# Gated attention block and ternary feed-forward on 8 cores: the last rows of the Gram stage and the first group of v and gate in another order, s moved from the output weights to v times gate, w1 loads from SyncE's queue

**Profile.** The page is one execution under the profiler, slowest core; times in us unless marked ns, Lnnn a source line. Parts: engine busy times, 40 slices in busy tenths (PEclk is TensorE's granted clock), DMA queues, the critical chain, the costliest instruction groups (busy, mean ns, idle before and its releaser), DMA issues.

```text
span 2149.7 us, 27205 instructions; the slowest of 8 cores (2141.7 to 2149.7 us)
## 1 busy us (share of the span) xinstructions
PE 2087.7 (97%) x10274; PEld 976.5 (45%) x10274; DVE 717.0 (33%) x996; ACT 632.3 (29%) x985; POOL 446.4 (21%) x255
## 2 busy tenths in 40 slices
PE   4899999999889999999999999999999999999999
PEld 1444444555434444444444444444444444444444
DVE  3444413357746665665665430000000000000001
ACT  2344423676542131231221322121212130303030
POOL 2466630000495135144142220000000000000000
PEclk9999999999999999999999999999999999999999
DMA  8123222786764564565554393202020202020101
GB/s 188 60 89 108 89 79 88 221 237 153 149 211 150 154 210 133 157 200 151 168 176 147 115 316 119 79 20 78 18 81 8 91 1 98 1 96 3 59 1 40
DMA packets 73839, 244.12 MB, mean 114 GB/s; under 512 B 8432, under 2 KB 8560, under 8 KB 69360
## 3 DMA queue, kind: packets, MB, share of 16 engines
q1 hardware_dynamic: 63216, 221.40, 32.7%
q0 software_dynamic: 5888, 12.59, 3.9%
q10 hardware_dynamic: 4608, 8.39, 1.3%
HBM read 187.83 MB, written 67.11 MB: 119 GB/s over the span
## 4 chain that ended last, share of the span: by engine, by line
PE 90%; DVE 2%; issue 2%; DMA 2%; ACTq 2%; ACT 1%; POOL 0%; SPq 0%; DVEq 0%; POOLq 0%
PE psum L603 21%; PE psum L585 20%; PE psum L548 19%; PE psum L451 10%; PE psum L568 9%; PE psum L489 9%; ACTq L685 2%; DMA xin<-x 1%; PE psum L534 1%; PE psum L445 1%; DMA wabs<-w 1%; PE psum L438 1%; DVE simrow L793 1%; DVE simrow L790 0%; DVE simrow L785 0%
## 5 line engine op out<-in xcount | busy, mean ns | idle before, releaser
L548 PE MATMUL psum<-nTr,whid 128*128 128x512 bf16 x2048 | 449.2, 381 | 8.6 <-ACT v L673 7.4
L585 PE MATMUL psum<-yTr,w1s 128*128 128x512 bf16 x2048 | 445.3, 380 | 4.2 <-ACT h L699 4.2
L603 PE MATMUL psum<-w2s,h 128*128 128x512 bf16 x2048 | 443.3, 379 | 0.0
L699 ACT ACTIVATE h<-psum,pp_sb 128x512 bf16<-128x512 f32 x256 | 175.6, 687 | 650.3 <-PE psum L585 650.3
L934 DVE TENSOR_TENSOR xr<-psum,xr 128x512 f32<-128x512 f32 x64 | 44.3, 692 | 826.0 <-PE psum L603 826.0
L585 PEld LDWEIGHTS psum<-yTr,w1s 128*128 128x128 bf16 x2048 | 200.7, 98 | 246.5 <-issue 6.6
L548 PEld LDWEIGHTS psum<-nTr,whid 128*128 128x128 bf16 x2048 | 199.8, 98 | 248.1 <-issue 14.5
L603 PEld LDWEIGHTS psum<-w2s,h 128*128 128x128 bf16 x2048 | 200.4, 98 | 241.6
L489 PE MATMUL psum<-qk 128*128 128x512 bf16 (+3 forms) x1280 | 242.2, 350 | 1.8 <-DVE gsb L777 0.9
L451 PE MATMUL psum<-wqk_sb,nTw 128*128 128x512 bf16 x1024 | 231.2, 385 | 0.0
L568 PE MATMUL psum<-wout,A 128*128 128x512 bf16 x1024 | 223.7, 379 | 0.0
(11 more groups left out here) (73 smaller groups left out, 1069.2 us busy)
## 6 DMA issues: line engine op xcount, KB each, us to landing
wabs<-w SPq DMA_DIRECT2D x64, 512.0 KB, 6.1
qin<-w SPq DMA_DIRECT2D x64, 512.0 KB, 4.0
xin<-x SPq DMA_DIRECT2D x32, 512.0 KB, 3.6
xr<-x SPq DMA_DIRECT2D x32, 512.0 KB, 7.2
x_h<-xr SPq DMA_DIRECT2D x32, 512.0 KB, 3.7
xr<-x_h SPq DMA_DIRECT2D x32, 512.0 KB, 3.4
out<-xr SPq DMA_DIRECT2D x31, 512.0 KB, 2.7
nT_h<-nTw SPq DMA_DIRECT2D x8, 1024.0 KB, 6.1
```

The source lines that it names most:

```text
L548: mm = e.matmul(bank(ug % 4), whid[u][:, c * 128:(c + 1) * 128], nTr[g % 2][:, c * 512:(c + 1) * 512], start=(c == 0), stop=(c == 7))
L585: mm = e.matmul(bank(uf % 4), w1s[j][:, c * 128:(c + 1) * 128], yTr[g % 2][:, c * 512:(c + 1) * 512], start=(c == 0), stop=(c == 7))
L603: mm = e.matmul(bank(4 + uo % 3), h1[j][:, rows(i)], w2s[j][:, n * 512:(n + 1) * 512], start=(j == 0), stop=(j == 31))
L699: e.activation(out=h1[j], in_=bank(uf % 4), func=AF.Gelu, bias=fb1[:, j:j + 1]).then_inc(a_g, 1)
```

**Starting point.**

- time, median of 3 runs: 2153.35 us (2151.4 to 2249.48)
- profiled execution: 2151.24 us
- its span on the slowest core (others from 2141.7): 2149.7 us
- TensorE matmuls busy: 2087.7 us (97%)
- VectorE busy: 717.0 us (33%)
- ScalarE busy: 632.3 us (29%)
- GpSimd busy: 446.4 us (21%)
- chain that ended last, share of TensorE: 90%
- Gram stage, TensorE: 296.7 to 565.5 us
- first group of v and gate, TensorE: 566.7 to 633.1 us
- first feed-forward group starts: 1255.4 us

**Task.**

```python
normed = (x - mu) * rsqrt(var + eps) * ln_g + ln_b
v, gate = split(silu(normed @ W_hidden + b_hidden))      # 2 x 2048
qk = silu(normed @ W_qk + b_qk)                          # 2048
q, k = qk * g0 + b0, qk * g1 + b1
sim = einsum('id,iD->dD', q, k) / seq_len                # 2048 x 2048
s = sum(softmax(sim, -1), -1)                            # one number for each column of v
attn = ((v * s) * gate) @ W_out + b_out
n = layernorm(x); x1 = x + n + attn(n)   # attn adds its own input; y = layernorm(x1)
h = gelu(y @ ternary(W1).T + b1)
out = x1 + h @ ternary(W2).T + b2
# ternary(w) = clip(round(w / mean|w|), -1, 1)
```

**Change tried.** In the Gram stage, TensorE runs the mirrors of the finished blocks (those of rows below 4 times `lowest`) ahead of the wait for the newest copy, and no longer at the end of the row. VectorE evicts row r before it takes the reciprocal of row r - 1, and takes the reciprocal of row 12 before it evicts row 15; ScalarE's `rowsum(12)` comes ahead of the first group. In the first group the three passes of `post` for rows 13, 14 and 15 are spread over the steps jj = 0 to 8, one in each, where they had stood three together at jj = 0, 3 and 6; exponentials move from jj = 2, 5, 8 to 3, 6, 9, row sums from jj = 0, 3, 6, 9 to 5, 8, 11.

The output weights are no longer read as float32 and scaled by s on GpSimd (16 operations); GpSimd's queue loads them straight into bf16, all 16 of them after its loads of whid. VectorE multiplies s into v times gate instead: the tensor_tensor of A becomes a scalar_tensor_tensor, in all eight groups. The loads of x 4 and 5 and of the first two chunks to quantize come first on SyncE's queue after row 15.

The 32 loads of the quantized w1 are issued by SyncE, ahead of its first 8 of w2, and no longer by ScalarE. The declarations (no `wst` tiles, `ld_wout` for `ld_wst`, no `g_ws`) are left out of the diff.

```diff
...
@@ -225,9 +224,6 @@
                 e.wait_ge(a_abs, k - 3)
             e.dma_start(out=wabs[k % 4], in_=src).then_inc(ld_wabs[k % 4], 16)
 
-        def load_wst(k):
-            e.dma_start(out=wst[k % 4], in_=wout_d[k]).then_inc(ld_wst[k % 4], 16)
-
         def load_x(T):
             e.dma_start(out=xr[T % 6], in_=x_d[rows(T), :]).then_inc(ld_xr[T % 6], 16)
 
@@ -240,27 +236,18 @@
             e.dma_start(out=x1_h[rows(T), :], in_=xr[T % 6]).then_inc(st_x1[T % 6], 16)
 
         e.wait_ge(p_row, 16)
-        load_wst(0)
-        load_wst(1)
         e.dma_start(out=boutb, in_=bout_d).then_inc(ld_bout, 16)
         e.wait_ge(a_abs, 64)
-        load_wst(2)
-        load_wst(3)
-        for k in range(4, 16):
-            e.wait_ge(g_ws, k - 3)
-            load_wst(k)
+        load_x(4)
+        load_x(5)
+        load_q(0)
+        load_q(1)
         e.wait_ge(v_post, 48)
         for T in range(4):
             load_x(T)
         e.dma_start(out=fb2b, in_=fb2_d).then_inc(ld_fb2, 16)
         e.wait_ge(a_sum, 15)
         e.dma_start(out=nTr[1], in_=nT_h[1]).then_inc(ld_nT[1], 16)
-        e.wait_ge(g_ws, 14)
-        load_q(0)
-        load_q(1)
-        e.wait_ge(g_ws, 16)
-        load_x(4)
-        load_x(5)
         for g in range(NG):
             if g >= 1:
                 e.wait_ge(p_h, 32 * g)
@@ -289,6 +276,8 @@
                 e.wait_ge(p_h, 256)
                 e.wait_ge(v_A, 128)
                 e.wait_ge(g_r1, 64)
+                for j in range(32):
+                    e.dma_start(out=w1s[j], in_=w1q_h[j]).then_inc(ld_w1[j // 4], 16)
                 for j in range(8):
                     e.dma_start(out=w2s[j], in_=w2q_h[j]).then_inc(ld_w2[j // 4], 16)
                 e.wait_ge(st_yT[1], 16)
@@ -390,11 +379,7 @@
             e.dma_start(out=whid[u], in_=whid_d[j]).then_inc(ld_whid[u % 8], 16)
 
         for k in range(16):
-            e.wait_ge(p_row, 16)
-            e.wait_ge(ld_wst[k % 4], 16 * (k // 4 + 1))
-            e.wait_ge(a_sum, k + 1)
-            e.tensor_scalar(out=wout[k], in0=wst[k % 4], scalar1=s_sb[:, k:k + 1], scalar2=None,
-                            op0=ALU.mult).then_inc(g_ws, 1)
+            e.dma_start(out=wout[k], in_=wout_d[k]).then_inc(ld_wout[k // 4], 16)
 
         def residual(T):
             e.wait_ge(ld_xr[T % 6], 16 * (T // 6 + 1))
@@ -510,14 +495,16 @@
                         pm = e.matmul(bank(4, c, 1), ssum[:, rows(c)], onesf[:, 0:1], start=True, stop=True)
                     pm.then_inc(p_Spp, 1)
             if r > 0:
+                for c in range(4 * lowest):
+                    if c == 0:
+                        e.wait_ge(a_raw, 4 * lowest)
+                    mirror(r, c)
                 e.wait_ge(a_raw, r)
                 if r == 1:
                     e.wait_ge(v_p2, 6)
                 for c in range(4 * lowest, r):
                     mirror(r, c)
                 mm = gram(r, lowest, r % 4)
-                for c in range(4 * lowest):
-                    mm = mirror(r, c)
             mm.then_inc(p_row, 1)
             if r == 0:
                 e.wait_ge(g_S, 31)
@@ -563,8 +550,8 @@
                     for j in range(16):
                         if i == 0 and n == 0:
                             e.wait_ge(v_A, 16 * g + j + 1)
-                            if g == 0:
-                                e.wait_ge(g_ws, j + 1)
+                            if g == 0 and j % 4 == 0:
+                                e.wait_ge(ld_wout[j // 4], 64)
                         mm = e.matmul(bank(4 + uo % 3), A[j][:, rows(i)], wout[j][:, n * 512:(n + 1) * 512],
                                       start=(j == 0), stop=(j == 15))
                     mm.then_inc(p_o, 1)
@@ -663,6 +650,7 @@
                 rowsum(r - 1)
 
         exp(12)
+        rowsum(12)
         for g in range(NG):
             for u in range(32):
                 ug = 32 * g + u
@@ -673,16 +661,11 @@
                 e.activation(out=vgt[(ug // 2) % 2][hv], in_=bank(ug % 4), func=AF.Silu,
                              bias=bhid[:, 16 * hv + jj:16 * hv + jj + 1]).then_inc(a_h, 1)
                 if g == 0 and hv == 1:
-                    if jj in (2, 5, 8):
-                        exp(13 + (jj - 2) // 3)
-                    if jj in (0, 3, 6, 9):
-                        rowsum(12 + jj // 3)
-
-        e.wait_ge(p_h, 256)
-        e.wait_ge(st_q[0], 16 * 32)
-        e.wait_ge(st_q[1], 16 * 32)
-        for j in range(32):
-            e.dma_start(out=w1s[j], in_=w1q_h[j]).then_inc(ld_w1[j // 4], 16)
+                    if jj in (3, 6, 9):
+                        exp(12 + jj // 3)
+                    if jj in (5, 8, 11):
+                        rowsum(12 + (jj - 2) // 3)
+
         for g in range(NG):
             for j in range(32):
                 uf = 32 * g + j
@@ -785,15 +768,24 @@
             e.scalar_tensor_tensor(out=simslot(r), in0=psum[:, 2048 * (r % 2):2048 * (r % 2) + 2048],
                                    scalar=g0n[:, r:r + 1], in1=g1b, op0=ALU.mult, op1=ALU.mult).then_inc(v_t, 1)
 
-        def post(r):
+        def post_gs(r):
             e.wait_ge(v_t, r + 1)
             e.scalar_tensor_tensor(out=simslot(r), in0=gsb, scalar=b0n[:, r:r + 1], in1=simslot(r),
                                    op0=ALU.mult, op1=ALU.add).then_inc(v_post, 1)
+
+        def post_b1(r):
             e.wait_ge(v_post, 3 * r + 1)
             e.scalar_tensor_tensor(out=simslot(r), in0=b1b, scalar=gam[:, r:r + 1], in1=simslot(r),
                                    op0=ALU.mult, op1=ALU.add).then_inc(v_post, 1)
+
+        def post_max(r):
             e.wait_ge(v_post, 3 * r + 2)
             e.reduce_max(nmax[:, r:r + 1], simslot(r), axis=AX, negate=True).then_inc(v_post, 1)
+
+        def post(r):
+            post_gs(r)
+            post_b1(r)
+            post_max(r)
 
         def recip(r):
             e.wait_ge(a_exp, r + 1)
@@ -811,14 +803,15 @@
         e.wait_ge(ld_b1, 16)
         post(0)
         for r in range(1, 12):
+            evict_row(r)
             recip(r - 1)
-            evict_row(r)
             post(r)
         evict_row(12)
         recip(11)
         evict_row(13)
         post(12)
         evict_row(14)
+        recip(12)
         e.wait_ge(a_abs, 64)
         e.reduce_sum(abs2[:, 0:1], absacc[:, 0:32], axis=AX).then_inc(v_ab, 1)
         e.reduce_sum(abs2[:, 1:2], absacc[:, 32:64], axis=AX).then_inc(v_ab, 1)
@@ -831,7 +824,10 @@
                 e.wait_ge(p_o, 8 * g)
             if i == 0:
                 e.wait_ge(p_row, 16)
-            e.tensor_tensor(out=A[jj], in0=vgt[i % 2][0], in1=vgt[i % 2][1], op=ALU.mult).then_inc(v_A, 1)
+            if g == 0:
+                e.wait_ge(a_sum, jj + 1)
+            e.scalar_tensor_tensor(out=A[jj], in0=vgt[i % 2][0], scalar=s_sb[:, jj:jj + 1], in1=vgt[i % 2][1],
+                                   op0=ALU.mult, op1=ALU.mult).then_inc(v_A, 1)
 
         def quantize(k):
             lo, hi = (thr[:, 2:3], thr[:, 0:1]) if k < 32 else (thr[:, 3:4], thr[:, 1:2])
@@ -883,11 +879,11 @@
             for jj in range(16):
                 make_A(g, jj)
                 if g == 0:
-                    if jj in (0, 3, 6, 9):
-                        recip(12 + jj // 3)
-                    if jj in (0, 3, 6):
-                        post(13 + jj // 3)
-                    if jj == 9:
+                    if jj in (4, 7, 10):
+                        recip(13 + (jj - 4) // 3)
+                    if jj < 9:
+                        (post_gs, post_b1, post_max)[jj % 3](13 + jj // 3)
+                    if jj == 11:
                         e.wait_ge(p_abs, 1)
                         e.tensor_scalar(out=thr[:, 0:2], in0=bank(7, 0, 2), scalar1=1.0 / (FF * D), scalar2=1e-8,
                                         op0=ALU.mult, op1=ALU.max).then_inc(v_ab, 1)
```

More of the change, by code:

```diff
@@ L93, in build_nc @@
            for i in range(2)]
-    wst = [at("wst%d" % i, [blk(7, 4096), blk(9, 4096), R0, R0 + 4096][i], 1024, F32) for i in range(4)]
     qin = [at("qin%d" % i, [blk(7, 4096), blk(9, 4096)][i], 1024, F32) for i in range(2)]
@@ L168, in build_nc @@
     ld_brow = sems("ld_brow", 4)
-    ld_wabs, ld_whid, ld_nT, ld_wst = sems("ld_wabs", 4), sems("ld_whid", 8), sems("ld_nT", 2), sems("ld_wst", 4)
+    ld_wabs, ld_whid, ld_nT, ld_wout = sems("ld_wabs", 4), sems("ld_whid", 8), sems("ld_nT", 2), sems("ld_wout", 4)
     ld_xr, ld_q, ld_bout, ld_fb2 = sems("ld_xr", 6), sems("ld_q", 2), sem("ld_bout"), sem("ld_fb2")
@@ L180, in build_nc @@
     v_x1, v_st3, v_y, v_yT, v_o = [sem(n) for n in ("v_x1", "v_st3", "v_y", "v_yT", "v_o")]
-    g_pw, g_S, g_ws, g_r1, g_pw3, g_x1b = [sem(n) for n in ("g_pw", "g_S", "g_ws", "g_r1", "g_pw3", "g_x1b")]
+    g_pw, g_S, g_r1, g_pw3, g_x1b = [sem(n) for n in ("g_pw", "g_S", "g_r1", "g_pw3", "g_x1b")]
     def simslot(r):
```

**Effect.** The kernel now needs 0.59% less time.

The changed kernel takes 2140.45 us at the median of 20 runs (2138.94 at the lowest), beside 2152.81 us of the kernel before in the same number of runs: ratio 0.9941, interval 0.9919 to 0.9963. That is about 12.5 us less.

A forecast was written before the change was run, and what follows sets the result against it. The prediction took TensorE to bound the kernel: gains of 6.5 + 7.5 + 5.8 = 19.8 us, less 4 us charged for the output weights' arrival, with 2136 us as likeliest time, range 2129 to 2145.

The forecast's parts named there:

- the end of the Gram stage: Gram stage's end: evicting first lets VectorE run ahead, mirrors fill part; about 2 us of waits stay, 6.5 us gained.
- the first group of v and gate: First group: spread post passes let Silu and A keep step, gaining 7.5 of 10.5 us of waits and low clock.
- the start of the feed-forward: Feed-forward start: SyncE issues w1 in time, removing the first Gelu wait and slow matmuls behind it, gaining 5.8 us.
- off the path: Fused multiply in A on VectorE: claimed to cost VectorE something without delaying the kernel; nothing charged.
- the first term: The gain forecast at the end of the Gram stage, 6.5 us.
- The arrival of the output weights: Output weights' loads, queued behind whid and beside x with DMA engines full, needed some 15 us earlier; 4 us charged.

**Why the prediction was right in its time and wrong in some of its terms.**

The change was worth 12.5 us because three stretches of TensorE's work became shorter (the end of the Gram stage, the first group of v and gate, and the start of the feed-forward), together about 14.5 us on the median core and 18 us on the slowest, and because a new wait appeared, 5.7 us, in a place that the prediction had called off the path. The forecast of 2136 us, with a range of 2129 to 2145, lies 4.5 us below the measured 2140.45 us. Its terms add up to 15.8 us, which from 2153.35 us gives 2137.5; the other 1.5 us were rounded off in the forecast. Two wrong terms, 4 us charged where nothing was lost and nothing charged where 5.7 us were lost, nearly cancelled. That was luck, and so in part was the size of the first term.

**The end of the Gram stage: the cause right, the size met by a term that was not in the sum.** The prediction said that VectorE sets the end of this stage, that evicting a row before the reciprocal of the row before lets it run ahead, and that 6.5 us go. The stage went from 269.5 to 263.7 us, 5.8 us less. With the eviction order alone in the old kernel it took 264.6 us, so the order on VectorE carries 4.9 us and the earlier mirrors 0.9 us. What was forecast to stay at the end, about 2 us, was 4.8 us in one piece: row 12's passes still stand ahead of the eviction of row 14. So the waits here, 7.5 us for copies and 1.2 us for the eviction, shrank by 3.9 us, not by 6.5. Most of the rest is TensorE's clock, which the forecast had not counted in this stage: in the kernel before, the longest of these waits, 5.18 us, was followed by a granted clock of 0.56, and the 32 matmuls behind it took 5.25 us; in the kernel after, without that wait, they take 3.66 us.

**The first group of v and gate: the cause right, 1.2 us too much.** The prediction took 7.5 of 10.5 us of waits for Silu and low clock, by spreading VectorE's passes so that Silu and A keep step. The group went from 66.6 to 60.3 us, and with the old order put back into the changed kernel it took 66.5 us again, with 6.8 us of waits for Silu in place of 2.8. What the prediction left out is where the low clock goes. On the slowest core of the kernel before there was one low stretch inside the Gram stage and one inside the group, behind a wait of 3.3 us; in the one after there is one, at the start of the group, behind the 4.8 us wait just ahead of it, with a granted clock of 0.54 for 5 us. With the Gram order alone in the old kernel the first group became 2.2 us longer, 68.8 us: 0.8 us of that are longer waits for Silu, and the rest fits the low clock that had moved into it, though no run measured it apart. With only the eviction moved, the wait was 2.9 us, and the clock fell behind it too (0.67 from 560 to 565 us); the group took 68.6 us. The shorter first group owes its size to the spread order and, in a part that was not taken apart, to the scalings that GpSimd no longer does and to the sum of row 12, which now stands ahead of the group. Both also had to make good the fused multiply, which in the old kernel lengthened this group by 1.7 us.

**The start of the feed-forward: the mechanism right, the size that of one core.** The prediction took 5.8 us from the timeline of the slowest core, where ScalarE was busy for 37.4 us with the issues of 32 loads. That core had 894.3 us in the feed-forward; the other cores had 888.5 to 893.3, and with the issues on SyncE, alone in the old kernel as in the changed one, all cores take 888.2 to 888.5 us. So 5.8 us is right for the slowest core of that profile and 2.4 us for the median core. On the core where the issues took 33.2 us TensorE did not wait; where they took 34.1 to 37.4 us it waited 0.9 to 4.2 us.

**The fused multiply "off the path": wrong, and the largest miss.** The prediction said that multiplying s into v times gate costs VectorE something, off the path. It costs the kernel 5.7 us: the stretch from the first product with the output weights to the feed-forward, with the seven other groups in it, took 628.0 in place of 622.3 us. With the fused form alone put into the old kernel it took 627.8 us; with the plain product put back into those seven groups of the changed kernel, which leaves s out there, it took 622.3 us, and the cores ended at 2128.9 us at the median in place of 2135.9 (about 1 us of that lies ahead of the Gram stage, where the two kernels are the same). The cause is thus shown from both sides. The form takes 752 ns at the median where the plain one takes 426 ns, and VectorE is busy for only 62 to 63% of the time in these groups. But at one place in each group, behind the third A, stands a copy out of PSUM that the transposes of y on TensorE wait for, and before the change it ended with no slack: the transposes started without a wait, 0.15 us after the copy's end. There A starts while GpSimd's add runs and ends only behind it: 0.29 us after the add in the plain form and 0.55 us after it in the fused one. The add itself starts 0.54 us later, as the GpSimd pass ahead of it begins 0.27 us later and takes 1.64 in place of 1.37 us. Together 0.8 us per group reach TensorE.

The Trainium skill, "VectorE: DVE Perf Modes", section "The perf-mode tier table", has tensor_tensor on bf16 in SBUF at twice the base rate. The 426 ns of the plain form beside the 752 ns of the fused one agree with that, if the fused form goes at the base rate. "SBUF — State Buffer" in the Trainium skill, section "Who interferes with whom", says that a VectorE instruction with two SBUF inputs contends with a GpSimd instruction that reads SBUF, and calls the port pair that they share an exclusive lock. The traces agree, as A lasts 1.80 us in the plain and 2.61 us in the fused form beside GpSimd's add and ends just after it.

**The arrival of the output weights: charged 4 us, cost nothing.** The prediction feared that loads queued behind others, with the DMA engines full at 590 us, would land late. The engines were indeed full (share 1.05 to 1.08) up to 610 us, but the last output weights had landed by 613.6 us, and the first product with them, at 620.8 us, waited for none. The charge of 4 us hid most of the missing 5.7 us.

**What to carry to other kernels.**

Whether an instruction on an engine with much idle time is off the path is asked at each place where it stands ahead of something that the bottleneck engine needs, not of the stage's busy share: here 0.33 us more on a VectorE instruction of 0.43 us cost TensorE 0.8 us in each of seven groups. Before a scalar is folded into an elementwise product, compare the durations of the two forms on the chip, and count that the folding repeats in every group while what it replaces was done once. Read a wait that the change should remove on all cores, since the slowest one shows the largest. And count the slow matmuls behind a wait with it, both where the wait stood and where another is left: here the low clock left the Gram stage and came back at the start of the first group.

**What had not been expected of the hardware.**

The same 32 DMA issues took 33.2 us on ScalarE's queue on one core and 37.4 us on another in the same execution, and 19.6 to 21.6 us on SyncE's queue at the same place of the program, on the undisturbed cores of two runs. TensorE's granted clock was at or near its lower level behind waits of 5.2 us (0.56 from 555 to 558.5 us of the kernel before), of 3.3 us (0.51 from 600 to 606 us there) and of 4.8 us (0.54 from 560 to 565 us of the kernel after), while behind the waits of 1.2 and 1.6 us of the first group after the change it stayed at 1.00.
